# A graph layer and a selective-scan layer in one kernel: pairs of channel blocks share a PSUM bank, and projections, output product and residual additions change places

## The edit

The sums of two channel blocks fill the two halves of one yp bank, so one gate of 512 columns takes the place of two of 256. u is projected into pb, and the output product into yp bank 1; z pairs 1 and 3 use yp bank 0. The two residual additions are made by TensorE, which adds x (or the saved x1) through the identity into the sum, and ScalarE copies the results out of PSUM; the second layer norm reads the PSUM bank. Exp of softplus is taken for each pair of blocks in the step behind its dt product, where one Exp took all eight. The AT_ places change: u pairs start at steps 0, 4, 8, 12 and their gate comes three steps later, where it came two steps after 3, 7, 11, 15; the x product goes from 18 to 17, the first z pair from 13 to 25, and the copy of the output to step 9. `LATE_C` is empty.

```diff
-AT_U = (3, 7, 11, 15)
-AT_Z = (13, 26, 28, 30)
-AT_X = 18
-AT_DT = (20, 20, 21, 22)
-AT_EXP, AT_LN, AT_DELTA, AT_DU = 23, 24, 25, 26
-
-
-AT_GATE7 = 2
-AT_OUT = (3, 5, 5, 7, 9, 10, 10, 11)
-AT_ADD = 12
+AT_U = (0, 4, 8, 12)
+U_TAPS, U_TANH, U_GATE = 1, 2, 3
+AT_X, X_KEEP = 17, 1
+AT_DT = (19, 20, 21, 22)
+
+AT_Z = (25, 27, 28, 30)
+AT_LN, AT_DELTA, AT_DU = 24, 25, 26
+
+
+AT_GATE3 = 2
+AT_OUT = (3, 4, 5, 6, 6, 7, 7, 8)
+AT_ADD = 9
+
...
-        def dt_bank(p):
-            return yp[:, 1, :, :] if p == 1 else pb[:, :, :]
+        def z_bank(p):
+            return pb[:, :, :] if p % 2 == 0 else yp[:, 0, :, :]
...
                     if at == AT_T:
                         bank(5 + 5 * k)
                         gt = gb[:, :, :].rearrange("p a w -> p (a w)")
+                        if k == ROUNDS - 1:
+
+                            mm(gt, ident[:, :], xin[:, g.par, :, :].rearrange("p b d -> p (b d)"),
+                               start=True, stop=False, skip_group_check=True)
                         for b in range(GB):
                             for f in range(F):
-                                last = nc.tensor.transpose(gt[:, b * D + f * P:b * D + (f + 1) * P],
-                                                           hT[:, f, b * L:(b + 1) * L], ident[:, :])
+                                o = gt[:, b * D + f * P:b * D + (f + 1) * P]
+                                h = hT[:, f, b * L:(b + 1) * L]
+                                if k == ROUNDS - 1:
+                                    last = mm(o, h, ident[:, :], start=False, stop=True, skip_group_check=True)
+                                else:
+                                    last = nc.tensor.transpose(o, h, ident[:, :])
                         last.then_inc(gnn_mm, 1)
...
-                    wait(pe, y_gated, C * g.n - C + p)
-                    if p >= 2:
-                        pe.wait_ge(u2_done, NU * g.n + p - 1)
-                    in_proj(yp[:, (p + 1) % 2, :, :], 2 * p).then_inc(u_mm, 1)
-                if n - 1 in AT_U:
-                    p = AT_U.index(n - 1)
+                        wait(pe, z_done, NU * g.n)
+                    wait(pe, u2_done, NU * g.n + p)
+                    in_proj(pb[:, :, :], 2 * p).then_inc(u_mm, 1)
...
-                            o = yp[:, (p + 1) % 2, i, :].rearrange("p (b l) -> p b l", b=GB)[:, :, j:L]
+                            o = pb[:, i, :].rearrange("p (b l) -> p b l", b=GB)[:, :, j:L]
...
-                        last = mm(yp[:, (p + 1) % 2, i, :], cub[:, e:e + P], ones[:, :],
...
                 if n in AT_Z:
                     p = AT_Z.index(n)
-                    if p == 0 and tl:
-                        pe.wait_ge(out_added, g.n - 1)
-                    if p == 1:
+                    if p == 0:
                         pe.wait_ge(dt_read, NU * g.n + NU)
-                    wait(pe, z_done, NU * g.n + p)
-                    in_proj(pb[:, :, :], C + 2 * p).then_inc(z_mm, 1)
+                    elif p == 1:
+
+                        wait(pe, y_gated, NU * g.n - NU + 3)
+                    else:
+                        pe.wait_ge(z_done, NU * g.n + p - 1)
+                    in_proj(z_bank(p), C + 2 * p).then_inc(z_mm, 1)
...
                 if n == AT_X:
                     pe.wait_ge(u2_done, NU * g.n + NU)
-                    pe.wait_ge(z_done, NU * g.n + 1)
...
+                if n in AT_DT:
+                    p = AT_DT.index(n)
                     if p == 0:
                         pe.wait_ge(dt_done, g.n + 1)
                         pe.wait_ge(bc_kept, 16 * g.n + 16)
-                    elif p == 1:
-                        wait(pe, y_gated, C * g.n - C + 4)
                     else:
-                        pe.wait_ge(dt_read, NU * g.n + 2 * p - 3)
+                        pe.wait_ge(dt_read, NU * g.n + p)
                     for i in range(2):
                         c = 2 * p + i
-                        last = mm(dt_bank(p)[:, i, :], wdt[:, c * P:(c + 1) * P], dt_sb[:, :],
+                        last = mm(pb[:, i, :], wdt[:, c * P:(c + 1) * P], dt_sb[:, :],
                                   start=(i == 0), stop=True, skip_group_check=True)
                     last.then_inc(dt_mm, 1)
...
-            def state_sum(g, m, pr):
+            def state_sum(g, m):
                 c, q = divmod(m, NQ)
-                if q == 0:
-
-                    wait(pe, y_gated, C * g.n + c - 1)
-                    if pr and 1 <= c <= NU:
-                        pe.wait_ge(u2_done, NU * pr.n + c)
-                    if pr and c == NU + 1:
-                        pe.wait_ge(dt_read, NU * pr.n + 2)
-
-                    mm(yp[:, c % 2, 0, :], dg[:, c, :], u2[:, g.par, c, :], start=True, stop=False,
-                       skip_group_check=True)
+                p, i = divmod(c, 2)
+                bank = yp[:, p % 2, :, :]
+                if i == 0 and q == 0:
+
+                    if p == 0:
+                        pe.wait_ge(z_done, NU * g.n + NU)
+                    if p == 1:
+                        wait(pe, out_added, g.n)
+                    wait(pe, y_gated, NU * g.n + p - 1)
+
+                    for k in range(2):
+                        mm(bank[:, k, :], dg[:, c + k, :], u2[:, g.par, c + k, :], start=(k == 0), stop=False,
+                           skip_group_check=True)
...
-                    last = mm(yp[r * CD:(r + 1) * CD, c % 2, 0, :], ksum[:, :], src[:, r, :],
+                    last = mm(bank[r * CD:(r + 1) * CD, i, :], ksum[:, :], src[:, r, :],
...
-            def out_part(g, part, sc):
+            def out_part(g, part):
+                bank = yp[:, 1, :, :]
                 b, c0 = divmod(part * GB * C // len(AT_OUT), C)
                 if part == 0:
-                    wait(pe, out_added, g.n)
-                    if sc:
-                        pe.wait_ge(z_done, NU * sc.n + NU)
+
+                    pe.wait_ge(y_gated, NU * g.n + NU)
                     for i in range(GB):
-                        mm(pb[:, i, :], ones[:, 0:P], bf2[:, :],
+                        mm(bank[:, i, :], ones[:, 0:P], bf2[:, :],
                            start=(i == 0), stop=False, skip_group_check=True)
                 for c in range(c0, c0 + GB * C // len(AT_OUT)):
-                    if b == 0:
-                        pe.wait_ge(y_gated, C * g.n + c + 1)
-                    last = mm(pb[:, b, :], sz2[:, g.par, c, b * L:(b + 1) * L], wf[:, c, :],
-                              start=False, stop=(c == C - 1), skip_group_check=True)
+                    last = mm(bank[:, b, :], sz2[:, g.par, c, b * L:(b + 1) * L], wf[:, c, :],
+                              start=False, stop=False, skip_group_check=True)
                 if part == len(AT_OUT) - 1:
-                    last.then_inc(out_mm, 1)
+
+                    pe.wait_ge(x1_saved, 16 * g.n + 16)
+                    mm(bank.rearrange("p a w -> p (a w)"), ident[:, :],
+                       x1b[:, g.par, :, :].rearrange("p b d -> p (b d)"),
+                       start=False, stop=True, skip_group_check=True).then_inc(out_mm, 1)
...
+                if n == AT_X1:
+
+                    act.wait_ge(stats_done, 2 * g.n + 2)
+                    wait(act, x1_saved, 16 * g.n)
+                    fn(x1[:, :, :].rearrange("p b d -> p (b d)"),
+                       gb[:, :, :].rearrange("p a w -> p (a w)"), ACT.Copy).then_inc(gnn_read, 1)
                 if n == AT_NORM2:
-                    normalise(1, x1, 2 * g.n + 2)
+                    normalise(1, gb, 2 * g.n + 2)
...
                     p = AT_U.index(n)
                     act.wait_ge(u_mm, NU * g.n + p + 1)
                     wait(act, conv_mm, NU * g.n + p)
-                    fn(u_sb[:, :, :], yp[:, (p + 1) % 2, :, :], ACT.Copy).then_inc(u_kept, 1)
-                if n - 2 in AT_U:
-                    p = AT_U.index(n - 2)
+                    fn(u_sb[:, :, :], pb[:, :, :], ACT.Copy).then_inc(u_kept, 1)
+                if n - U_TANH in AT_U:
+                    p = AT_U.index(n - U_TANH)
                     act.wait_ge(conv_mm, NU * g.n + p + 1)
                     wait(act, u2_done, NU * g.n + p)
-                    fn(uth[:, :, :], yp[:, (p + 1) % 2, :, :], ACT.Tanh, scale=0.5).then_inc(u_tanh, 1)
-                if n - 1 in AT_Z:
-                    z_gate(g, AT_Z.index(n - 1))
-                if n == AT_X + 1:
+                    fn(uth[:, :, :], pb[:, :, :], ACT.Tanh, scale=0.5).then_inc(u_tanh, 1)
+                if n == AT_X + X_KEEP:
                     act.wait_ge(x_mm, g.n + 1)
                     fn(dt_sb[0:DR, :], pb[2 * NS:2 * NS + DR, 0, :], ACT.Copy).then_inc(dt_done, 1)
                     wait(act, bc_out, 16 * g.n)
                     fn(bc_row[:, :], pb[0:2 * NS, 0, :], ACT.Copy).then_inc(bc_kept, 16)
...
+                if n - 1 in AT_DT:
+                    p = AT_DT.index(n - 1)
+                    act.wait_ge(dt_read, NU * g.n + p + 1)
```

(115 more changed lines are left out.)

## The program it belongs to

```python
# x (64, 128, 256), float32 throughout
def gnn(x, in_mat, out_mat, ...):            # in_mat = out_mat = adj
    h = x
    for _ in range(3):
        a_in = jnp.einsum('nm,bmd->bnd', in_mat, h)
        a_out = jnp.einsum('nm,bmd->bnd', out_mat, h)
        av = jnp.concatenate([a_in, a_out], axis=-1)
        z = jax.nn.sigmoid(_lin(av, w3_w, w3_b) + _lin(h, u3_w, u3_b))
        r = jax.nn.sigmoid(_lin(av, w4_w, w4_b) + _lin(h, u3_w, u3_b))
        hv = jnp.tanh(_lin(av, w5_w, w5_b) + _lin(r * h, u5_w, u5_b))
        h = (1.0 - z) * h + z * hv
    return h

def ffn(x, ...):                             # D_INNER 1024, D_STATE 16, DT_RANK 32, D_CONV 4
    h = jnp.einsum('bli,oi->blo', x, W_fc1) + b_fc1
    xz = jnp.einsum('bld,ed->ble', h, W_in)
    u, z = jnp.split(xz, 2, axis=-1)
    u_pad = jnp.pad(u, ((0, 0), (D_CONV - 1, 0), (0, 0)))
    u = sum((u_pad[:, k:k + u.shape[1], :] * conv_w[:, k] for k in range(D_CONV))) + conv_b
    u = jax.nn.silu(u)
    dbc = jnp.einsum('bld,ed->ble', u, W_xproj)
    dt, B_ssm, C_ssm = jnp.split(dbc, [DT_RANK, DT_RANK + D_STATE], axis=-1)
    delta = jax.nn.softplus(jnp.einsum('blr,dr->bld', dt, W_dt) + b_dt)
    A = -jnp.exp(A_log)
    def step(h, ins):
        d_t, B_t, C_t, u_t = ins
        dA = jnp.exp(d_t[..., None] * A)
        h = dA * h + (d_t * u_t)[..., None] * B_t[:, None, :]
        return (h, jnp.einsum('bds,bs->bd', h, C_t))
    y = scan(step) + u * Dp
    y = y * jax.nn.silu(z)
    return jnp.einsum('bld,od->blo', jnp.einsum('bld,ed->ble', y, W_out), W_fc2) + b_fc2

x = x + gnn(layernorm(x), adj, adj, ...)
x = x + ffn(layernorm(x), ...)
```

## Where the time went without the edit

| | before |
|---|---|
| time, median of 3 runs (lowest to highest) | 4659.27 us (4651.42 to 4664.23) |
| the profiled execution's own time | 4656.25 us |
| its span in the trace | 4654.4 us |
| TensorE busy | 3752.7 us (81%) |
| VectorE busy | 3748.2 us (81%) |
| GpSimd busy | 3735.4 us (80%) |
| ScalarE busy | 2653.5 us (57%) |
| mean granted TensorE clock | 0.871 |
| chain that ended last | POOL 57%, issue 24%, PE 7% |

### Profiler output for the unedited kernel

The page is one execution under the profiler, slowest core; times in us unless marked ns, Lnnn a source line. Parts: engine busy times, 40 slices in busy tenths (PEclk is TensorE's granted clock), DMA queues, the critical chain, the costliest instruction groups (busy, mean ns, idle before and its releaser), DMA issues.

```text
span 4654.4 us, 65247 instructions
## 1 busy us (share of the span) xinstructions
PE 3752.7 (81%) x21088; PEld 2495.6 (54%) x21088; DVE 3748.2 (81%) x3109; ACT 2653.5 (57%) x5891; POOL 3735.4 (80%) x1740
## 2 busy tenths in 40 slices
PE   6788877888878898787888877888877888878774
PEld 3555555565545565555555555565554565555542
DVE  1288888888888888888888888888888888888887
ACT  1365665565556665565665655665555565555664
POOL 0078888788888888888788888888887888978898
PEclk9898888888888988888898888899888898888976
DMA  2042433323333433333323333333333333333342
GB/s 91 12 105 80 106 92 92 96 71 87 100 85 98 98 69 91 96 94 90 98 69 96 91 94 95 93 79 97 80 98 94 89 75 97 84 94 96 92 104 57
DMA packets 404340, 410.17 MB, mean 88 GB/s; under 512 B 42205, under 2 KB 390622, under 8 KB 403456
## 3 DMA queue, kind: packets, MB, share of 16 engines
q1 hardware_dynamic: 403968, 405.48, 34.7%
HBM read 320.38 MB, written 76.55 MB: 85 GB/s over the span
## 4 chain that ended last, share of the span: by engine, by line
POOL 57%; issue 24%; PE 7%; DVE 4%; DMA 4%; ACT 2%; SPq 1%; POOLq 0%; DVEq 0%; ACTq 0%
POOL dbu L994 40%; POOL hs L1004 16%; DMA du<-du_rows 3%; PE gb L437 2%; DVE dA L914 1%; DVE hs L914 1%; PE yp L526 1%; SPq L337 1%; PE yp L497 1%; PE pb L417 1%; ACT dA L761 1%; PE yp L586 1%; POOL rstd L981 0%; DMA u<-in_wout 0%; DVE hc L924 0%
## 5 line engine op out<-in xcount | busy, mean ns | idle before, releaser
L994 POOL TENSOR_TENSOR dbu<-du,bc 128x1024 f32<-128x1024 f32 x1024 | 2469.5, 2421 | 655.7 <-DVE hs L914 464.6
L761 ACT ACTIVATE dA<-d,par 128x256 f32<-128x256 f32 x4096 | 1701.9, 466 | 850.4 <-DVE hc L924 538.8
L914 DVE TENSOR_TENSOR_SCAN dA<-dA,dbu 128x1024 f32<-128x1024 f32 x512 | 1171.2, 2287 | 300.6 <-POOL dbu L994 189.8
L1004 POOL TENSOR_TENSOR hs<-hs,bc 128x1024 f32<-128x1024 f32 x512 | 1238.2, 2418 | 1.7 <-DVE hs L914 1.7
L914 DVE TENSOR_TENSOR_SCAN hs<-dA,dbu 128x1024 f32<-128x1024 f32 x512 | 1168.2, 2282 | 11.6 <-ACT dA L761 10.3
L924 DVE TENSOR_TENSOR hc<-dA,bc 128x1024 f32<-128x1024 f32 x512 | 627.0, 1225 | 25.2 <-DVE dA L914 6.1
L586 PE MATMUL yp<-hs,ksum 128*32 128x256 f32 x4096 | 373.1, 440 | 240.0 <-POOL hs L1004 239.4
L526 PE MATMUL yp<-u_sb,cw 128*128 128x256 f32 (+3 forms) x2048 | 472.9, 376 | 1.7 <-ACT u_sb L717 1.4
L586 PE MATMUL yp<-hc,ksum 128*32 128x256 f32 x4096 | 375.7, 443 | 58.7 <-issue 53.6
L526 PEld LDWEIGHTS yp<-u_sb,cw 128*128 128x128 f32 x2048 | 377.6, 189 | 63.5 <-ACT u_sb L717 4.2
L497 PE MATMUL pb<-xnT,win 128*128 128x256 f32 x1024 | 316.6, 442 | 73.6 <-DVE sz L880 73.6
(11 more groups left out here) (125 smaller groups left out, 4821.6 us busy)
## 6 DMA issues: line engine op xcount, KB each, us to landing
du<-du_rows SPq DMA_DIRECT2D x1024, 128.0 KB, 3.2
d<-d_rows SPq DMA_DIRECT2D x1024, 128.0 KB, 2.8
bc<-bc_rows SPq DMA_DIRECT2D x256, 128.0 KB, 3.0
d_rows<-delta SPq DMA_DIRECT2D x32, 896.0 KB, 5.0
du_rows<-du SPq DMA_DIRECT2D x32, 896.0 KB, 7.4
xin<-in_x SPq DMA_DIRECT2D x32, 256.0 KB, 6.9
x1b<-x SPq DMA_DIRECT2D x32, 256.0 KB, 2.3
out<-x1b SPq DMA_DIRECT2D x32, 256.0 KB, 2.2
```

The lines of the kernel that those rows point to most:

```text
L761: last = fn(dA[:, n % 2, r, :], d4[:, qt % 2, c % CQ * R + r, :], ACT.Exp, scale=col("alog", n * R + r))
L914: nc.vector.tensor_tensor_scan(dst, a, dbu[:, n % 2, :, :].rearrange("p s w -> p (s w)"), 0.0, ALU.mult, ALU.add).then_inc(scanned, 1)
L994: tt(dbu[:, n % 2, :, :], du4[:, qt % 2, c % CQ * R:c % CQ * R + R, :], bc[:, g.par, 0, q, :].unsqueeze(1).to_broadcast([P, R, W]), ALU.mu ...
L1004: tt(h, h, bc[:, g.par, 1, q, :].unsqueeze(1).to_broadcast([P, R, W]), ALU.mult).then_inc(hs_done, 1)
```

## A guess before measuring

The prediction took GpSimd and VectorE to bound the kernel together, with GpSimd's two products (3707.7 us) as floor. Its terms, 190 + 30 + 70 - 40 = 250 us saved, gave 4410 us, from 4290 to 4570.

## Measured

New time over old: 1.0037, so close to no change.

The changed kernel takes 4672.84 us (median of 7 runs, 4670.8 to 4681.49), the kernel before 4659.78 us in the same session: a ratio of 1.0037, with a 95% interval of 1.002 to 1.0054. A gain of some 250 us had been forecast; it became 13 us slower.

The account below looks back on a forecast made before the run.

Parts of the forecast that it names:

- GpSimd and VectorE bound the kernel together: Steady state, through the two-deep dbu, dA, hc and hs buffers: GpSimd's two products, 115.9 us a group, are the floor.
- Most of the 279.5 us before the u gate go, and 190 us of them are gain: VectorE's wait for ScalarE's tanh: the u gate three steps behind its projection removes most, about 190 us gained.
- 30 us from VectorE's additions and gates: VectorE loses both residual additions (22.1 + 21.8 us) and pairs its gates (106.8 us before); 30 us of that on the path.
- 70 us from the earlier du rows: GpSimd's 136.2 us wait for du rows: the x product one step earlier lets them land earlier, 70 us gained.
- The single bank, ScalarE's copies and a fourth z gate cost 40 us: Single projection bank, ScalarE's two added copies and a fourth z gate in the heavy last steps may cost 40 us.
- The other side that the prediction named: u pairs share one bank, ScalarE waits for TensorE, late decays hold scans: 2.5 us more a group, near 4740 us; slower 0.08.

## Review

### Why the prediction was wrong

**Main cause.** In steps 4 to 17 of the 32 scan steps of every group, 58 of 139 us, TensorE was busy without a gap, at a granted clock of 1.00 (its full 2.4 GHz), already before the change. It largely set the pace there: with half of the output product left out of the kernel before, 4.2 us of matmuls a group and nothing else, a group became 2.77 us shorter and the kernel took 4586.8 us, against 4659.27. The change rearranged TensorE's work, and only part of it left the full stretch. Steps 11 to 17 became 4.07 us shorter (27.56 to 23.49), steps 4 to 10 became 3.89 us longer (30.88 to 34.77), and a group takes 139.24 us, where it took 139.34. In steps 4 to 10 of the changed kernel the output product, a u projection, the hv products and the taps (the convolution) of the third u pair stand ahead of the state sum for which VectorE's gate of the first pair of channel blocks waits, 4.44 us in each group. Shown by the runs: with that gate two steps later the kernel took 4610.74 us, with the taps behind the sum 4644.8 us, and with half of the output product left out 4551.29 us, against 4672.84 us. The loss comes from the two ends of the execution, 16 us between the two that were traced: the first scan starts 6.8 us later, the first three groups take 7.0 us more, and the last three with the tail behind them 4.6 us; the groups between give back 2.6. Why the ends grew is not shown.

**"GpSimd and VectorE bound the kernel together."** This step failed first. The prediction took GpSimd's two products, 115.9 us of each group, as the floor, and all time above it as stalls of GpSimd and VectorE that a change of order could remove; TensorE's own work had no term. The shares of the whole span, 81%, 81% and 80%, make TensorE look like the others. By stretch TensorE had 58.42 of 58.42 us in steps 4 to 17 and 7.83 of 14.70 in steps 0 to 3. Leaving half of the output product out of the kernel before, which takes no work from VectorE or GpSimd, made it 72 us faster. A trap lies beside this one: the Trainium skill, Perfetto Trace Analysis, Identifying the Most-Contended Engine, says that matmul busy time is no good measure of how close a kernel is to its roofline, the limit that the engine's peak sets. Here a row without a gap did mark the engine that held most of the pace, which took the run with less matmul work to show.

**"Most of the 279.5 us before the u gate go, and 190 us of them are gain."** The first half came true: 30.6 us are left. The second did not: a group of the changed kernel is as long as before. VectorE waited there for ScalarE's tanh, and ScalarE for TensorE. For the second and fourth u pair it waited for the taps; for the first and third, which have 2.92 and 3.42 of the 8.28 us a group, the taps were done and ScalarE stood ahead of the tanh, in its own order, for the graph layer's adjacency product (L467). So it was not the taps that those two lacked time for. The third pair of a group in the kernel before (start, us, engine, line):

```profile
2381.18 0.27 PE L529 MATMUL yp<-ones,cub 96*128 96x256 bf16 x1
...
2381.95 1.16 PE L467 MATMUL gb<-adj_sb,h_tok 128*128 128x128 f32 x8
...
2383.15 0.60 ACT L687 ACTIVATE a_sb<-gb 128x512 f32<-128x512 f32 x1 [3.17 <-PE gb L467]
...
2383.64 0.59 ACT L722 ACTIVATE uth<-yp 128x512 f32<-128x512 f32 x1
...
2384.27 0.69 DVE L885 SCALAR_TENSOR_TENSOR u<-uth,yp 128x512 f32<-128x512 f32 x1 [3.43 <-ACT uth L722]
```

In both cases the far end is TensorE's queue, and taking VectorE's wait away takes nothing from it. The kernel before with just its first three u gates a step later became 63 us slower: 244.3 us of wait went, and 298.2 us came up at four other instructions that need TensorE's results. That run does not price the wait by itself, since TensorE there had to wait 76 us more for the later gate. What the change did gain in steps 11 to 17 came together with the move of TensorE's own work to other steps (27.56 to 21.21 us busy there in the group read).

**"30 us from VectorE's additions and gates."** The work went, 43.9 us of additions and 19.3 us of gates, though VectorE's whole busy time fell by 38.7 us only. No run shows what it was worth at the end. Putting the output's addition back on VectorE left the kernel at 4668.49 us, beside 4672.84.

**"70 us from the earlier du rows."** The wait went as foreseen: GpSimd's 136.2 us of wait for those rows fell to 3.1. Little of it reached the end. Steps 23 to 26 fell by 0.38 us a group, 12 us in 32 groups, since VectorE now waits 3.53 us at step 23 for dA from ScalarE (2.21 before), its delta operation takes 4.16 us in place of 3.37 (the du operation behind it 2.35 in place of 2.86), and a z gate of 0.68 us now stands in these steps.

**"The single bank, ScalarE's copies and a fourth z gate cost 40 us."** The size was wrong, and so was the place. Steps 4 to 10 alone became 3.89 us longer, some 124 us in 32 groups. The new waits there, 2.13 us in step 9 and 4.44 us in step 10, come from the order of TensorE's queue, which the prediction didn't count. The single bank itself shows as 59.2 us in which TensorE waits for VectorE's u gates before the next projection. The other side that the prediction named, ScalarE held by TensorE in order so that decays come late and a group grows by 2.5 us, is there as the 2.13 us of step 9, but a group did not grow.

### What to carry to other kernels

A wait is worth what the engine at the far end of it can give: follow it back until an engine is found that was not itself waiting, and ask whether the change takes work from that one. Read busy time by stretch of the pipeline, since an engine at 81% of the span may be at 100% in one stretch and near half in another. Where an in-order queue is full, look at what stands ahead of each result that another engine waits for, and move the work to a stretch where the queue has gaps, or the waiting instruction further on: in the changed kernel the latter took away 131.2 us of wait and gave 62 us of time.

### What was not expected of the hardware

VectorE's delta operation, which reads two SBUF tensors, and GpSimd's product slow each other when they meet. From the changed kernel's timeline of GpSimd, then of VectorE:

```profile
2308.55 2.35 POOL L1008 TENSOR_TENSOR dbu<-du,bc 128x1024 f32<-128x1024 f32 x1 [2.88 <-DVE hs L931]
2310.86 4.39 POOL L1018 TENSOR_TENSOR hs<-hs,bc 128x1024 f32<-128x1024 f32 x1
```

```profile
2308.80 4.25 DVE L906 SCALAR_TENSOR_TENSOR delta<-delta,du 128x2048 f32<-128x2048 f32 x1 [0.34 <-ACT du L759]
...
2317.62 2.29 DVE L910 TENSOR_TENSOR du<-delta,u 128x2048 f32<-128x2048 f32 x1
```

With GpSimd idle, an operation of the same size takes 2.29 us (L910), and so did the shortest delta of either kernel; beside GpSimd's products delta takes 4.25 us, and the hs product 4.39 in place of 2.35. Each loses about 2 us, the length of the overlap with one instruction of the other. The Trainium skill, SBUF — State Buffer, Who interferes with whom, says that a VectorE instruction with two SBUF inputs contends with a GpSimd instruction that reads SBUF, that the ports which they share are an exclusive lock, and that the order of issue decides which of them blocks. The rows agree: dbu, which was first, keeps its 2.35 us while delta loses 2 us, and hs, which comes second to delta, loses 2 us in its turn. In the kernel before delta took 3.37 us in the mean, from 2.29 to 4.25, and the du operation 2.86; in the changed kernel delta takes 4.16 and du 2.35. Why the meeting moved is not shown.

The granted TensorE clock of steps 0 to 3 was higher where TensorE had more to do there: 0.54 in the group of the kernel before (7.83 of 14.70 us busy, near the lower level of 1.2 GHz) and 0.89 in that of the changed kernel (13.08 of 14.48), and 0.871 against 0.897 in the whole execution. It gave no time back: steps 0 to 3 are 14.5 us long in both kernels, of which GpSimd is busy 13.3 us in the mean of the 26 middle groups of each.
